# A macaron layer on one core: the order of routing, layer norms, bias and weight splits inside the dense part of the first feed-forward

### Which function is being tuned?

```python
# x (8, 256, 128); D = 128, F = 352, E = 8 experts, TOP_K = 2, H = 16 heads of 8
def ffn(x):                                    # on layernorm(x)
    scores = softmax(xt @ router_w)
    expert_weights, expert_idx = top_k(scores, 2)
    h = gelu(einsum('td,edf->tef', xt, w1), approximate=False) * einsum('td,edf->tef', xt, v1)
    y = einsum('tef,efd->ted', h, w2)
    yk = take_along_axis(y, expert_idx[:, :, None], axis=1)
    return sum(expert_weights[:, :, None] * yk, axis=1) + bias

def attn(x):                                   # on layernorm(x)
    q, k, v = split(x @ qkv_w.T);  q, k = rotary(q), rotary(k)
    w = softmax(q @ k.T * SCALE + alibi)
    return (w @ v) @ proj_w.T + proj_b

x = x + 0.5 * ffn(layernorm(x))
x = x + attn(layernorm(x))
x = x + 0.5 * ffn(layernorm(x))
```

### What was edited?

The order of the loads changes: x of chunk 1 comes before the expert numbers and the bias, and `w2` moves behind x of chunks 2 and 3. The bias signals the same counter as the expert numbers, and GpSimd adds it to x of chunk 0 before it scales the slopes. The statistics of chunks 1 and 2 stand ahead of the first low split on VectorE, and the norm of chunk 1 ahead of the gates on ScalarE. The calls inside the 24 steps stand at other steps, `route_top` is cut in two (`route_index` is the first half), and the splits and accumulates have lists of their own. The transposes of the first sorted rows come ahead of the last two `dense_down`, the last `dense_add` comes after the first `xbT_low`, and the statistics of attention's norm for chunk 0 after block 0. The hooks in the blocks come two blocks later for the most part (three for some).

```diff
+UP_HIGH = [0, 2, 5, 7, 11, 14, 17]
+UP_LOW = [1, 3, 7, 9, 13, 16, 19]
 def s1_early(n):
-    first = [0] * 14 + [0, 1, 2, 4, 5, 6, 8, 9, 10, 12, 13, 14, 16]
-    return range(first[n], first[n + 1]) if 14 <= n < 26 else range(0)
+    first = [0] * 16 + [0, 1, 2, 4, 5, 6, 8, 9, 10, 12, 13, 14, 16]
+    return range(first[n], first[n + 1]) if 16 <= n < 28 else range(0)
...
             up_in(0)
+            x_in(1)
             sp.dma_start(ids[:, :, :], expert_ids).then_inc(ids_landed, 16)
-            sp.dma_start(hbias[:, :], ffn_bias.partition_broadcast(P)).then_inc(const_landed, 16)
-            x_in(1)
-            for k, (f, w) in enumerate(FCH):
-                sp.dma_start(wd[0:w, :, k, :], w2[:, f:f + w, :].rearrange("e p d -> p e d")).then_inc(down_landed, 16)
-            sp.dma_start(dist_t_sb, dist_t).then_inc(trig_landed, 16)
+            sp.dma_start(hbias[:, :], ffn_bias.partition_broadcast(P)).then_inc(ids_landed, 16)
             x_in(2)
             up_in(1)
             x_in(3)
+            sp.dma_start(dist_t_sb, dist_t).then_inc(trig_landed, 16)
+            for k, (f, w) in enumerate(FCH):
+                sp.dma_start(wd[0:w, :, k, :], w2[:, f:f + w, :].rearrange("e p d -> p e d")).then_inc(down_landed, 16)
             up_in(2)
...  (GpSimd)
-            pool.wait_ge(const_landed, 16 * 4)
+            pool.wait_ge(ids_landed, 32)
+            add_ffn_bias(0, 0)
+            pool.wait_ge(const_landed, 16 * 3)
             nc.gpsimd.tensor_scalar(slope8[:, :], slope8[:, :], 8.0, None, ALU.mult).then_inc(slope_done, 1)
-            add_ffn_bias(0, 0)
...  (ScalarE)
+                if r == 0:
+                    act.wait_ge(dv_full, 3 * E)
                 xbT_high(r, FIRST_G[r])
...
-                for b, ln, lev0 in ((0, 0, 7), (1, 5, 15)):
+                for b, ln, lev0 in ((0, 2, 9), (1, 8, 17)):
...
+            ln_of(1)
             gates(0, 0, slice(0, DT))
             for i in range(3 * E):
                 dense_gelu(i)
-                if i % 3 == 0 and i // 3 + 1 < E:
-                    up_high(i // 3 + 1)
+                if i in UP_HIGH:
+                    up_high(UP_HIGH.index(i) + 1)
+                if i == 0:
+                    xT_of(1)
                 if i == 1:
+                    ln_of(2)
+                if i == 2:
                     act.wait_ge(idn_landed, 16)
                     nc.scalar.activation(idn_r[:, :], idn[:, :], copy).then_inc(idn_r_done, 1)
-                for c, ln in ((1, 2), (2, 4), (3, 7)):
-                    if i == ln:
-                        ln_apply(0, c, 4 * c, 4, lambda t: xn1[:, t - DT, 0, 0:D])
-                    if i == ln + 1:
-                        if c >= 2:
-                            act.wait_ge(lg_full[0], c - 1)
-                        xT_copy(0, c, xT1[c % 2], bank[4][:, :])
+                if i == 3:
+                    xT_of(2)
+                if i == 6:
+                    ln_of(3)
+                if i == 8:
+                    xT_of(3)
...  (VectorE)
+                if r == 0:
+                    dense_add(E - 1)
...
+                if n == 0:
+                    dve.wait_ge(dacc, DT * E)
+                    ln_stats(1, 0, 4)
...
+            for c in range(1, 3):
+                dve.wait_ge(xin[c], 16)
+                ln_stats(0, 4 * c, 4)
             up_low(0)
...
             for i in range(3 * E):
                 dense_hid(i)
+                if i in UP_LOW:
+                    up_low(UP_LOW.index(i) + 1)
...
-                if i % 3 == 1 and i // 3 + 1 < E:
-                    up_low(i // 3 + 1)
-                if i % 3 == 2 and i >= 5:
-                    dense_add(i // 3 - 1)
-                for c, st, ln in ((1, 1, 2), (2, 2, 4), (3, 4, 7)):
-                    if i == st:
-                        dve.wait_ge(xin[c], 16)
-                        ln_stats(0, 4 * c, 4)
-                    if i == ln + 2:
+                if i == 1:
+                    dve.wait_ge(xin[3], 16)
+                    ln_stats(0, 12, 4)
+                for c, again, index, hot, place in ((1, 2, 2, 3, 4), (2, 4, 5, 7, 8), (3, 8, 10, 11, 12)):
+                    if i == again:
                         copy_again(c)
-                    if i == ln + 3:
+                    if i == index:
                         route_max(0, c, routing_bank(c)[0])
-                        route_top(0, c, routing_bank(c)[0])
-                    if i == ln + 5:
+                        route_index(0, c, routing_bank(c)[0])
+                    if i == hot:
+                        route_top(0, c)
+                    if i == place:
                         route_pos(0, c, routing_bank(c)[1])
-                if 13 <= i < 16:
-                    block_table(0, i - 13)
-                if i == 16:
+                if i in (6, 9, 12, 15, 17, 20, 23):
+                    dense_add((6, 9, 12, 15, 17, 20, 23).index(i))
+                if i in (13, 16, 18):
+                    block_table(0, (13, 16, 18).index(i))
+                if i == 14:
                     zero_rows(0)
-                if i == 18:
+                if i == 21:
                     gates(0, 0, 4, slice(DT, NT))
-            dense_add(E - 1)
-            dve.wait_ge(dacc, DT * E)
-            ln_stats(1, 0, 4)
             blocks(0)
...  (TensorE)
                 xbT(FIRST_G[r])
                 if r == 0:
-                    pe.wait_ge(dgelu_done, 3 * E)
-                    pe.wait_ge(dacc, DT * E)
+
+                    dense_down(3 * E - 2)
+                    dense_down(3 * E - 1)
...
-                for b, at in ((0, 1), (1, 6)):
+                for b, at in ((0, 3), (1, 9)):
...
-            for i in range(3 * E + 2):
-                if i < 3 * E:
-                    dense_up(i)
-                for c, ln in ((1, 2), (2, 4), (3, 7)):
-                    if i == ln + 1:
+            for i in range(3 * E):
+                dense_up(i)
+                for c, turn, rank in ((1, 0, 4), (2, 3, 8), (3, 8, 12)):
+                    if i == turn:
                         dense_T(c)
-                    if i == ln + 2:
+                    if i == turn + 1:
                         if c >= 2:
                             pe.wait_ge(rt[0], rt_at(0, c - 2, 2 * DT if c == 2 else 2 * DT + 5))
                         logits(0, c, xT1[c % 2], routing_bank(c)[0])
-                    if i == ln + 4:
+                    if i == rank:
                         ranks(0, c, routing_bank(c)[1])
```

More of the change, by code:

```diff
@@ L417, in between_blocks @@
                     sp.dma_start(qs[i][FAR + 3:FAR + 6, :, :], d_far[:, 1]).then_inc(rows_landed, 16)
-                if 8 <= n < 13:
-                    stack_level(0, (0, 0, 0, 1, 1)[n - 8], (0, 1, 2, 0, 1)[n - 8])
-                if n == 13:
+                if 10 <= n < 15:
+                    stack_level(0, (0, 0, 0, 1, 1)[n - 10], (0, 1, 2, 0, 1)[n - 10])
+                if n == 15:
                     stack_level(0, 2, 0)
-                if 17 <= n < 22:
-                    stack_level(1, (0, 0, 0, 1, 1)[n - 17], (0, 1, 2, 0, 1)[n - 17])
-                if n == 22:
+                if 20 <= n < 25:
+                    stack_level(1, (0, 0, 0, 1, 1)[n - 20], (0, 1, 2, 0, 1)[n - 20])
+                if n == 25:
                     stack_level(1, 2, 0)
@@ L626, in _ @@
                     project_bias(0)
-                if n == 2:
+                if n == 5:
                     split_qk(0, 0)
-                if n == 4:
+                if n == 7:
                     split_qk(0, 1)
-                if n == 6:
+                if n == 9:
                     split_qk(0, 2)
-                if n == 5:
+                if n == 8:
                     project_bias(1)
-                if n == 9:
+                if n == 13:
                     split_qk(1, 0)
-                if n == 13:
+                if n == 16:
                     split_qk(1, 1)
-                if n == 15:
+                if n == 18:
                     split_qk(1, 2)
@@ L746, in between_blocks @@
                         part(b, 1)
-                if n == 28:
+                if n == 30:
                     max_high(0)
@@ L819, in _, with ln_of, xT_of @@
             nc.scalar.activation(xd_hi, bank[7][:, :], copy).then_inc(xd_step, 1)
+            def ln_of(c):
+                ln_apply(0, c, 4 * c, 4, lambda t: xn1[:, t - DT, 0, 0:D])
+            def xT_of(c):
+                if c >= 2:
+                    act.wait_ge(lg_full[0], c - 1)
+                xT_copy(0, c, xT1[c % 2], bank[4][:, :])
+            ln_of(1)
             gates(0, 0, slice(0, DT))
@@ L895, in route_max, with route_index @@
                     nc.vector.max(top[:, c * T + t, :], lg[:, 8 * t:8 * t + 8]).then_inc(rt[r], 1)
-            def route_top(r, c, lg):
+            def route_index(r, c, lg):
                 T = CHUNKS[r][0]
@@ L901, in route_top @@
                     nc.vector.max_index(ix[:, t, :], top[:, c * T + t, :], lg[:, 8 * t:8 * t + 8]).then_inc(rt[r], 1)
```

(18 more changed lines are left out.)

### What does the profiler show before the change?

One profiled execution on the slowest core, in us unless ns is written; L12 is line 12 of the kernel. 1 busy time (PEld: TensorE's weight loads), 2 busy tenths in 40 slices (PEclk: granted clock), 3 DMA queues, 4 the chain that ended last, 5 costly groups with the idle time before them and its releaser, 6 DMA issues.

```text
span 541.4 us, 10437 instructions
## 1 busy us (share of the span) xinstructions
PE 430.2 (79%) x3335; PEld 362.1 (67%) x3335; DVE 305.1 (56%) x892; ACT 239.8 (44%) x559; POOL 223.4 (41%) x311
## 2 busy tenths in 40 slices
PE   2868487889888988679899898989874059999960
PEld 1557276788787876457777686867552059999960
DVE  2654256677865646628586777747312425655536
ACT  3534135445443354445465656554552025555530
POOL 4223745846553241213434444423334406644440
PEclk9998778989999998979999999989996559999995
DMA  8920101122332011112120202020000112222118
GB/s 214 286 31 20 55 31 59 31 55 75 96 88 56 29 34 40 27 53 60 41 75 27 80 21 61 26 56 21 6 16 21 63 45 68 66 65 60 50 35 233
DMA packets 48312, 33.52 MB, mean 62 GB/s; under 512 B 5482, under 2 KB 45642, under 8 KB 48218
## 3 DMA queue, kind: packets, MB, share of 16 engines
q1 hardware_dynamic: 43220, 22.98, 16.6%
q0 software_dynamic: 4384, 9.48, 5.2%
q10 hardware_dynamic: 656, 0.40, 0.3%
HBM read 14.92 MB, written 11.50 MB: 49 GB/s over the span
## 4 chain that ended last, share of the span: by engine, by line
PE 57%; DVE 7%; issue 5%; ACT 5%; POOL 3%; DMA 3%; ACTq 1%; SPq 1%; DVEq 0%; POOLq 0%
PE bank L1344 6%; PE bank L1422 6%; PE bank L1446 5%; PE bank L1461 5%; PE bank L1337 4%; PE bank L1328 4%; PE bank L1330 4%; PE bank L1329 4%; PE bank L1425 3%; PE bank L1426 3%; PE bank L1449 2%; PE bank L1450 2%; PE bank L1319 1%; DVE nm L1133 1%; PE bank L1473 1%
## 5 line engine op out<-in xcount | busy, mean ns | idle before, releaser
L1133 DVE TENSOR_REDUCE nm<-bank 128x2 f32<-128x512 f32 x128 | 83.8, 684 | 44.4 <-PE bank L1426 42.4
L505 POOL DMA_INDIRECT yp<-scr,dest x70 | 67.7, 968 | 95.8 <-ACT scr L714 75.7
L803 ACT ACTIVATE stage<-bank 128x512 f32<-128x512 f32 x128 | 75.5, 596 | 69.5 <-PE bank L1450 66.2
L1328 PE MATMUL bank<-wu,xbT 128*128 x140 | 57.6, 411 | 4.8 <-DVE xbT L1031 4.0
L1344 PE MATMUL bank<-wd,scr 128*128 (+1 forms) x420 | 58.4, 275 | 0.7 <-ACT scr L707 0.7
L1422 PE MATMUL bank<-qk_rows 126*128 126x256 bf16 x256 | 51.3, 283 | 6.5 <-DVE nm L1133 6.3
L1039 DVE COPY scr<-bank 128x256 f32<-128x256 f32 x70 | 29.6, 423 | 45.8 <-PE bank L1337 27.7
L1344 PEld LDWEIGHTS bank<-wd,scr 128*128 128x128 f32 (+1 forms) x420 | 54.6, 191 | 1.2 <-issue 1.1
L1446 PE MATMUL bank<-qk_rows 128*128 128x256 bf16 x256 | 50.4, 279 | 2.3 <-DMA qk_rows<-wd 1.9
L1449 PE MATMUL bank<-near_hi,idn_r 128*128 128x256 f32 x128 | 47.5, 371 | 0.0
L725 ACT ACTIVATE scr<-bank 128x352 f32<-128x352 f32 x70 | 32.4, 464 | 34.0 <-PE bank L1330 28.4
(11 more groups left out here) (202 smaller groups left out, 953.3 us busy)
## 6 DMA issues: line engine op xcount, KB each, us to landing
qk_rows<-lev SPq DMA_DIRECT2D x96, 64.0 KB
scr<-xs SPq DMA_DIRECT2D x70, 64.5 KB
stage<-yp SPq DMA_DIRECT2D x8, 256.0 KB, 5.0
scr<-yp SPq DMA_DIRECT2D x6, 256.0 KB, 2.8
stage<-in_w SPq DMA_DIRECT2D x8, 176.0 KB, 3.5
stage<-in_v SPq DMA_DIRECT2D x8, 176.0 KB, 4.3
yp<-scr,dest POOLq DMA_INDIRECT x70
xres<-in_x SPq DMA_DIRECT2D x4, 256.0 KB, 5.6
```

Source lines behind the costliest of these rows:

```text
L505: nc.gpsimd.indirect_dma_start(out=yp[r][:, :], out_offset=bass.IndirectOffsetOnAxis(ap=dest[:, n:n + 1], axis=0), in_=ysb[:, n % YS, :], ...
L803: nc.scalar.activation(probs[:, g % RING, kt, 2 * (hp % 2):2 * (hp % 2) + 2, :], psS2[(b * 16 + j) % 3][:, :].rearrange("p (h n) -> p h n" ...
L1133: nc.vector.tensor_reduce(nm[:, qt, 2 * hp:2 * hp + 2], psS1[i % 2][:, :].rearrange("p (h n) -> p h n", h=2), AX.X, ALU.max, negate=True). ...
L1328: nc.tensor.matmul(dst, hi, moving(n, a), start=True, stop=False)
```

### What were the times without the change?

| | before |
|---|---|
| time, median of 3 | 542.54 us |
| the profiled execution's own time | 543.17 us |
| its span | 541.4 us |
| granted TensorE clock, mean | 0.916 |
| TensorE products / weight loads busy | 430.2 us (79%) / 362.1 us (67%) |
| VectorE / ScalarE / GpSimd busy | 305.1 / 239.8 / 223.4 us |

### What happened to the run time?

Change in run time: -3.4%.

The changed kernel takes 523.75 us, the median of 10 runs (521.46 to 526.72), against 542.38 us before (10 runs, 537.74 to 544.39). The ratio is 0.966, with a 95% interval of 0.9628 to 0.9692: faster by 18.6 us. The forecast was 534.0 us, in a range of 525 to 542. Some executions fall in a slower state of the chip; ratios and intervals here leave them out, medians and ranges do not.

The account below looks back on a forecast made before the run. The prediction took waits and low clock, not TensorE's products (some 55 us), to bound the dense part. Its terms, 6.5 + 2 + 2 - 2 = 8.5 us off 542.5, gave 534.0 us, range 525 to 542.

Parts of the forecast that it names:

- one cured stretch: Dense part, 40 to 50 us: the low clock of 0.76 behind TensorE's idle time goes, 2 us gained.
- the waits beside GpSimd's scatters: Dense part: waits like the 6.42 us before the product at 66.61 us remain, perhaps elsewhere; not counted.
- The 2 us booked as losses: Added norm and statistics cost up to 1 us at the start, late hooks before attention up to 1 us.
- waits for the second norm and the routing chain: Dense steps: of TensorE's waits of 2.21, 4.36, 1.45 and 1.46 us, 6.5 of 9.5 us go.
- end of the dense part: Before the first sorted block: with transposes ahead of the last two down products, about 2 of 2.71 us go.
- The fear that earlier scatters would add such a wait: Dense part: one more wait like 6.42 us, its low clock and late hooks give about 546 us; slower had chance 0.09.
- VectorE's 3.51 us wait for the bias: Before the first rank product: most of TensorE's 4.36 us goes back to it; loading and adding the bias earlier helps.

### Why was the prediction wrong?

The forecast was faster, and the kernel is faster, but by 18.6 us (542.38 to 523.75) and not by 8.5 us. The mechanism, fewer waits of TensorE and less half clock behind them, was right. Two steps of the sum failed. It priced the half clock as one cured stretch worth 2 us, where the products took 5.3 us less. And it put the waits beside GpSimd's scatters at nothing, as remaining whatever the order, where they shrank by 2.2 us of idle time, with 1.7 of the 5.3 us of product time at them. The 2 us booked as losses did not come either.

**The main cause of the outcome** is the new order of loads, statistics and calls up to the end of the 24 dense steps: with the transposes at the end of the dense part and the hooks in the sorted blocks put back, the kernel still took 526.4 us, 2.65% below before, out of 3.4%. The loads and the statistics alone gave 1.5%. With GpSimd's scatters kept out of the dense part in both kernels, its last up product ended at 85.5 us with the old order and at 72.4 us with the new one, 13.1 us apart. The new order takes away waits of TensorE and, with them, stretches of half clock.

Term by term, from TensorE's idle time and busy time up to the first sorted block, which starts 19.15 us earlier:

| term | forecast | in the traces |
|---|---|---|
| waits for the second norm and the routing chain | 6.5 us | 8.4 us (9.5 to 1.1) |
| half clock behind waits | 2 us | 5.3 us (products busy 72.6 to 67.3) |
| end of the dense part | 2 us | 2.7 us |
| waits of ScalarE and VectorE beside the scatters | 0 | 2.2 us net (11.5 to 8.8, and 0.4 of new small ones) |
| later start, late hooks | -2 us | none seen |

The remaining 0.5 us is one wait of 0.27 us and shorter gaps.

- *The clock was the term most mis-sized.* The forecast took one low stretch as cured, at 2 us. TensorE had been granted half the clock for 23.9 us between 17.6 us and the last up product, and after the change for 6.8 us. Each such stretch stood at or behind idle time: the clock fell at 37.9 us, in the 4.4 us without a product before 38.3 us, and at 61.8 us, within the 6.4 us before 66.6 us. At half the clock half of the busy time is lost, so an estimate from the busy time in each stretch is 3.2 us for the one that the forecast counted (6.45 us busy), and 5.1 us before and 3.4 us after for those beside the scatters (10.2 and 6.8 us busy): 4.9 us in all, near the 5.3 us by which the products took less. The Trainium skill, in "TensorE: Matmul & The Clock Gate" under "Why this matters for your kernels", says that gaps between bursts of products bring the half clock back; the traces agree for the longer waits. Behind the wait of 2.21 us that ended at 25.1 us the clock stayed full, and so it did behind the 2.71 us before the first block when the end alone was put back; after the change it fell at 55.1 us, behind waits of only 1.85 and 0.65 us. The half clock added 5.3 us to the 13.9 us less of idle time.
- *The waits beside the scatters were called fixed, and they are neither small nor fixed.* That they come from the scatters is shown: with the scatters held until the last GELU, no wait put down to "remote" (a cause that the profile can't name) is left in either kernel, and the dense part got 15.4 us shorter with the new order and 18.5 us with the old one. The scatters of sorted rows are the same 24 in both. After the change they begin at 28.7 us and not at 47.9 us, in three groups with gaps between, and TensorE idled 8.8 us for them in waits of at most 3.03 us, with 6.8 us of half clock at them, where it had idled 11.5 us in waits of up to 6.42 us, with 17 us of half clock. Why they cost less, by 3.1 us in the two kernels with the scatters held, is not shown. The fear that earlier scatters would add such a wait (546 us) had the sign wrong.
- *Which part of the scatters' work stops the two engines stays open.* VectorE stood before the products of steps 11 and 15 in the kernel before, with the bias alone moved, and with loads and statistics alone moved, 10 us earlier; the scatters moved with the steps, so these runs don't tell a place in the program from a time after the scatters' start. Places in the program alone are ruled out, since with the scatters held no step waits so. The page "Runtime: NRT & Kernel Launch" of the Trainium skill says under "Instruction fetch mechanics" that the engines fetch their instructions over DMA queues of their own, mostly hidden; that a fetch comes late beside the scatters would fit, but no run here shows it. Two things in the traces bear on it and do not settle it. The stops of VectorE come behind nearly the same number of its instructions in both orders (136 and 160 before, 137 and 162 after), though what these are differs. And packets of 8,192 bytes on an instruction queue start at 55.2 and 56.5 us in the kernel before, where ScalarE stands from 56.3 us; with the scatters held one started at 54.9 us and neither engine stood behind it.
- *The bias was read wrongly in one step.* VectorE's first accumulate adds to x, to which GpSimd adds the bias. The forecast took VectorE's 3.51 us wait for the bias as GpSimd waiting for constants. With the bias moved ahead of the slopes and off their counter, and nothing else, the time stayed (541.7 us, ratio 1.001, interval 0.9978 to 1.0042), and the wait was 3.05 us. GpSimd runs in order and stood at the deviations (the norm's factors) of chunk 3, whose statistics VectorE made only at step 4. With loads and statistics early and the bias at its old place, the wait was gone, the rank product waited 0.76 us and not 4.36, and the time fell by some 8.3 us (ratio 0.9846, interval 0.9779 to 0.9914). What fed the queue did it, not the place in the queue; whether the loads or the statistics is not told apart.
- *The end was right.* With the last down products, accumulate and statistics put back ahead of the first sorted rows, the wait of 2.71 us was back, and from the last up product to the first block it took 5.7 us and not 2.8 us; the whole took 527.9 us, ratio 0.9735 (0.9673 to 0.9797) beside 0.966 (0.9628 to 0.9692).
- *The two losses did not come.* The first up product starts at 13.30 us in both traces: the added statistics on VectorE fall into its idle time, and the added norm on ScalarE goes by before the first GELU, at 15.7 us in both. Attention starts 20.0 us earlier with the hooks of the sorted blocks late, so they took nothing of the 19.15 us; with end and hooks undone the ratio was 0.9735, the same as with the end alone undone.

### What carries over to other kernels?

When an engine waits for another that runs in order, look at what stood ahead in that engine's queue and at who fed that, before moving the operation itself: the bias waited behind statistics which a third engine made late. Price a wait of TensorE with the half clock at it: read the granted clock in the windows around it, and count every stretch that the change may cure. And a wait that the profile can't name is worth one run that takes its suspect out of the stretch; here that run showed 15.4 us in a dense part that ended at 87.9 us and 18.5 us in one that ended at 104.1 us.

### What did the runs show of the hardware that was not expected?

Beside scatters by GpSimd of 128 rows of 516 bytes, one every 1.26 us, ScalarE stood some 9.1 us in the kernel before with its input at hand, and VectorE 3.0 us more behind it, though neither waits for the scattered rows and the DMA share in that window (60 to 70 us) is 0.16. With the scatters held back the changed kernel's TensorE had one wait above 0.15 us from 13 us to 72.4 us, 0.66 us for a rank product; with them the same work ended 15.4 us later.
